# Layer 3's scores in two PSUM banks instead of four, and the second transpose of the other stream in its own bank ring

### What does this kernel compute?

```python
# layer 0, second branch
xn2 = _ln(x, ln2_w, ln2_b)
sx2 = _token_shift(xn2, state[:, i0])
xk = xn2 + sx2 * ffn_maa_k
xr = xn2 + sx2 * ffn_maa_r
rr = jax.nn.sigmoid(xr @ ffn_Wr.T)
kk = jnp.square(jax.nn.relu(xk @ ffn_Wk.T))
x = x + rr * (kk @ ffn_Wv.T)
...
# layer 3: latents = what layer 2 gave it as x's counterpart, 16 heads of 16
h = jnp.concatenate([x, latents], axis=1)
q = (latents @ q_w + q_b).reshape(b, k_len, NH, DH)
kv = (h @ kv_w + kv_b).reshape(b, p + k_len, NH, DH, 2)
kmat, v = (kv[..., 0], kv[..., 1])
attn = jnp.einsum('bkhd,bnhd->bhkn', q, kmat) / DH
attn = jnp.where(full_mask[:, None, None, :], attn, -jnp.inf)
attn = jax.nn.softmax(attn.astype(jnp.float32), axis=-1).astype(q.dtype)
attn_out = jnp.einsum('bhkn,bnhd->bkhd', attn, v).reshape(b, k_len, H)
attn_out = attn_out @ out_w + out_b + residual
out = rmsnorm(attn_out, postnorm_w)
out = jax.nn.gelu(out @ mlp_w1 + mlp_b1) @ mlp_w2 + mlp_b2
return out + residual
```

### What does the change do?

Layer 3's scores take banks 0 and 1 in turn, where they took 0, 1, 5 and 6; layer 1 and 2 have used 0 and 1 alone all along. `y_turn2`, which was fixed to bank 7, takes the next bank of stream y's ring (5, 6, 7). In that ring it is bank 7 again that comes next, and the three uses after it (`kk`, `rr`, `kv`) move from banks 7, 5, 6 to 5, 6, 7.

```diff
 XBANKS, YBANKS = [0, 1, 2, 3, 4], [5, 6, 7]
-SRING, TRING, OBANK = {1: [0, 1], 2: [0, 1], 3: [0, 1, 5, 6]}, [2, 3], 4
+SRING, TRING, OBANK = {1: [0, 1], 2: [0, 1], 3: [0, 1]}, [2, 3], 4
 VRING, ATTBANK = [5, 6], 7
...
-FIXED = {"y_bonus": VRING[0], "x_half1": 0, "x_half2": 0, "x_half3": 0, "y_turn2": ATTBANK}
+FIXED = {"y_bonus": VRING[0], "x_half1": 0, "x_half2": 0, "x_half3": 0}
```

### Where does the old version spend its time?

The page is one execution under the profiler, slowest core; times in us unless marked ns, Lnnn a source line. Parts: engine busy times, 40 slices in busy tenths (PEclk is TensorE's granted clock), DMA queues, the critical chain, the costliest instruction groups (busy, mean ns, idle before and its releaser), DMA issues.

```text
span 2512.6 us, 44883 instructions
## 1 busy us (share of the span) xinstructions
PE 2157.2 (86%) x15620; PEld 1479.0 (59%) x15620; DVE 1281.3 (51%) x2611; ACT 1216.8 (48%) x2507; POOL 643.9 (26%) x557
## 2 busy tenths in 40 slices
PE   5588988899888888988898888888988898898877
PEld 3356665565666656665565666656665565666555
DVE  1465455635545465455635545464455636545432
ACT  2254545455454544545445454545545445544443
POOL 3232122312313232132312312232231312312211
PEclk7799999999999999999999999999999999999989
DMA  6000000000000000000000000000000000000000
GB/s 185 9 10 6 18 5 16 3 5 18 5 18 2 14 10 5 18 5 16 3 5 18 6 18 1 14 10 5 18 5 18 1 5 18 6 18 1 5 1 5
DMA packets 82574, 34.76 MB, mean 14 GB/s; under 512 B 61892, under 2 KB 81640, under 8 KB 82408
## 3 DMA queue, kind: packets, MB, share of 16 engines
q1 hardware_dynamic: 80676, 30.85, 4.9%
q10 hardware_dynamic: 1732, 1.27, 0.2%
HBM read 27.91 MB, written 4.19 MB: 13 GB/s over the span
## 4 chain that ended last, share of the span: by engine, by line
issue 43%; PE 35%; POOL 13%; DVE 5%; ACT 3%; POOLq 0%; DVEq 0%; ACTq 0%
PE bank L1094 15%; PE bank L1445 5%; POOL scan L734 3%; POOL Kaug L750 2%; PE bank L1482 2%; PE bank L1362 2%; POOL arena L759 2%; PE bank L1244 2%; POOL b_tok L719 2%; PE bank L1185 1%; POOL x_w L725 1%; PE bank L1396 1%; DVE mx L1727 1%; PE bank L1087 1%; PE bank L1116 1%
## 5 line engine op out<-in xcount | busy, mean ns | idle before, releaser
L759 POOL TENSOR_TENSOR arena<-arena,head 128x512 f32<-128x512 f32 (+1 forms) x128 | 172.4, 1373 | 607.7 <-ACT arena L828 400.2
L957 ACT ACTIVATE probs<-probs 128x512 f32<-128x512 f32 x320 | 201.5, 630 | 261.0 <-DVE probs L1731 260.9
L1727 DVE TENSOR_REDUCE mx<-bank 128x8 f32<-128x512 f32 (+1 forms) x320 | 219.4, 686 | 134.5 <-PE bank L1318 71.1
L1244 PEld LDWEIGHTS bank<-ident,probs 128*128 128x128 f32 x1280 | 143.3, 143 | 195.4 <-issue 141.5
L1244 PE MATMUL bank<-ident,probs 128*128 128x128 f32 x1280 | 207.7, 285 | 56.1 <-ACT probs L957 41.0
L734 POOL TENSOR_TENSOR scan<-scan,rT 128x512 f32<-128x512 f32 x128 | 179.9, 1416 | 226.4 <-DVE scan L1664 226.4
L1731 DVE TENSOR_TENSOR probs<-bank,mx 128x512 f32<-128x512 f32 x320 | 221.3, 692 | 25.8
L828 ACT ACTIVATE probsT<-bank 128x512 f32<-128x512 f32 x320 | 188.6, 589 | 75.1 <-PE bank L1244 73.9
L807 ACT ACT_TABLE_LOAD x131 | 168.1, 1283 | 14.5 <-issue 12.2
L1318 PE MATMUL bank<-Kaug,Qaug 128*128 128x512 f32 x256 | 137.3, 629 | 29.9 <-POOL Kaug L750 17.0
L1027 ACT ACTIVATE arena<-bank,vec 128x256 f32<-128x256 f32 x256 | 107.5, 471 | 103.6 <-PE bank L1094 103.4
(11 more groups left out here) (239 smaller groups left out, 4208.0 us busy)
## 6 DMA issues: line engine op xcount, KB each, us to landing
Kaug<-in_mask_Bx1xSxS_ff SPq DMA_DIRECT2D x64, 128.0 KB, 2.7
x_tok<-in_x SPq DMA_DIRECT2D x16, 256.0 KB, 2.7
ctx_tok<-in_ctx SPq DMA_DIRECT2D x16, 256.0 KB, 2.7
out<-b_tok SPq DMA_DIRECT2D x16, 256.0 KB, 2.2
m_w<-in_L_xattn_mlp_w SPq DMA_DIRECT2D x2, 1024.0 KB
fc_w<-in_L_xattn_fc_w SPq DMA_DIRECT2D x1, 1024.0 KB
proj_w<-in_L_xattn_proj_w SPq DMA_DIRECT2D x1, 1024.0 KB
crow<-in_ctx SPq DMA_DIRECT2D x32, 4.0 KB
```

The source lines that it names most:

```text
L759: pool.tensor_tensor(block_keys(layer, p, c, of_pair), src[:, :, None, :].to_broadcast(shape), head4[:, None, :, None].to_broadcast(shape) ...
L957: act.activation(slot, slot, ACT.Exp).then_inc(sig[f"exp{layer}"], 1)
L1244: ins = pe.transpose(bank("T", layer, n)[:, m * P:(m + 1) * P], probs[n % 3][:, m * P:(m + 1) * P], ident[:])
L1727: dve.tensor_reduce(top, scores, AX, ALU.max).then_inc(sig["vector_step_x"], own_x.one())
```

### How long did it take before?

| what | value |
|---|---|
| time, median of 3 (lowest to highest) | 2509.95 us (2508.76 to 2515.36) |
| the profiled execution's own time | 2514.28 us |
| its span | 2512.6 us |
| mean granted clock of TensorE | 0.972 |
| PE busy | 2157.2 us (86%) |
| DVE busy | 1281.3 us (51%) |
| ACT busy | 1216.8 us (48%) |
| POOL busy | 643.9 us (26%) |
| PE idle time put down to nothing but issue, share of the chain that ended last | 43% |

### What happened to the run time?

Change in run time: +2.6%.

The kernel takes 2576.57 us (median of 4 runs, 2568.80 to 2586.55) against 2509.36 us of the kernel before, timed beside it: the ratio is 1.0263, with a 95% interval of 1.0244 to 1.0282, so about 66 us are lost. The prediction was 2561 us with a range of 2542 to 2574; the sign was right, and the loss was larger than the range allows.

The account below looks back on a forecast made before the run. No engine is full in layer 3's attention; the loop between TensorE, writing score pairs, and VectorE, draining them, bounds it. 16 tiles losing about 3.2 us each give 51 us, so 2561 us, range 2542 to 2574.

Parts of the forecast that it names:

- That layer 3's attention becomes a serial loop: Layer 3's attention: with two banks a pair can't start before VectorE has drained both steps before; 4.2 us each pair.
- The price of one turn, 4.2 us, three turns to the seventh step: Layer 3's attention: 1.46 us to the first reduction plus 2.74 us for VectorE's two steps; seventh step 3.3 us later.
- the sum: Layer 3's attention over all tiles: 16 x 3.2 = 51 us lost.
- That TensorE's transposes and value products fit into VectorE's 2.7 us and add nothing: Layer 3's attention: TensorE's other work between score pairs fits into the time of VectorE's two steps; no added time.
- That nothing behind the attention takes it up: Behind layer 3's attention: exponential, copy, output projection, norm and MLP wait in series, so each tile loses about 3.2 us.
- That the other stream's transposes and the three uses behind them cost nothing: Stream y's second transposes and three later uses change banks that are long free; no cost and no gain.

### Why the loss was forecast, and why it came out larger than the range

The main cause of the measured loss is the loop between TensorE and VectorE over two score banks: a pair of scores can only be written when VectorE has drained both steps of the pair before. In the attention it costs 3.68 us in each of 16 tiles, 59 us; with the clock kept up, the kernel with this loop took 2562.24 us, 49 more than the kernel before timed beside it (2513.05). A second cause on top, which the prediction didn't have, is that TensorE's clock falls after the new wait; in the attention it costs 0.76 us per tile, 12 us, and the time went from 2562.24 to 2576.57. Cutting the score banks alone gave 2577.59 us, the same as the whole change within the noise.

- **That layer 3's attention becomes a serial loop: right.** From the first to the seventh score step a tile took 9.27 us before and 13.71 on average after, and TensorE now waits for VectorE's drain, 2.85 us before the second pair.
- **The price of one turn, 4.2 us, three turns to the seventh step: a little small.** With TensorE kept busy during the first wait by transposes that nobody reads, so that the clock stayed at 1.00, the turns took 4.26, 4.25 and 4.44 us, together 12.95 instead of 12.6. The turn had been priced by VectorE's first pair and up to the end of its last operation. TensorE starts 2.80 us after the first reduction, not 2.74, and the last turn is 0.18 us longer: in the fifth and sixth step VectorE's difference begins about 0.81 us after its reduction, and in the first pair 0.73. A distance of 0.81 us could be read in the trace before. What lengthens it was not tested; the program has VectorE wait for a transpose there from the fourth step on, but in the last tile, with the same waits, the distance stays at 0.71 to 0.73. Besides, three turns of 4.2 us put the seventh step 3.3 us later, and the sum took 3.2 per tile. The three turns are underpriced by 0.35 us per tile, about 6 us in all, and the rounding by another 2.
- **That TensorE's transposes and value products fit into VectorE's 2.7 us and add nothing: this step failed.** It was put at nothing without a look at the clock. They fit at the full clock: with the wait filled, every pair waited for VectorE alone. But after the idle 2.85 us the granted clock was 0.64 over the second pair and the work behind it; four transposes took 1.06 us instead of 0.60, and the third pair started 0.4 us after its banks were free. In other tiles the clock fell earlier and the second pair's scores were slow themselves (14.07 us from first to seventh step at a clock of 0.76). Filling that one wait with transposes that nobody reads brought the time from 2576.57 to 2562.24 us, although it adds work.
- **That nothing behind the attention takes it up: right for the most part.** The exponential still began 1.53 us after the seventh reduction. From tile to tile the period grew from 150.2 to 154.1 us, 3.9 us where the attention grew by 4.3 (tiles two to fifteen). With the wait filled it was 3.3 of 3.7, and with the score banks alone cut 4.2 of 4.3. What gives the difference back between the seventh step and the next tile was not tested.
- **That the other stream's transposes and the three uses behind them cost nothing: right.** Moved alone they gave 2511.22 us, ratio 0.9994 (0.9981 to 1.0007).

The forecast sum was 16 x 3.2 = 51 us. By the runs it is 16 x (12.95 - 9.27) = 59 us for the loop and 16 x (13.71 - 12.95) = 12 us for the clock, 71 us in the attention, of which about 66 stand in the time. The 2562.24 us with the wait filled lie at the forecast 2561, so without the fallen clock the time would have been in the range. That it would have been so close is luck, as two errors cancel: the loop cost 8 us more in the attention than the sum has, and some 10 us came back elsewhere (59 us in the attention, 49 in the time).

That the clock can fall after a wait could be seen in the trace of the kernel before. There TensorE waits 15 times, in the other stream's scan, 1.82 or 1.83 us for GpSimd, and behind all 15 the granted clock falls to its lower level. In the kernel after, a wait of this length stands there 13 times, and the clock falls behind one of them. One such wait and the 3 us behind it, first before and then after the change:

```profile
486.55 1.08 PE L1198 MATMUL bank<-scan,pick 128*32 128x256 f32 x8 [1.83 <-POOL scan L734]
486.55:489.55 3.00, 3.00 (x16) 1.39 (x16) 2.88 (x4) 1.32 (x4) 1.56 (x2) 0.51 0.04 2
...
490.25 0.64 PE L1198 MATMUL bank<-scan,pick 128*32 128x256 f32 x8 [1.83 <-POOL scan L734]
490.25:493.25 3.00, 3.00 (x38) 2.00 (x39) 2.97 (x4) 1.92 (x5) 1.66 (x2) 1.00 0.11 6
```

The second and fourth lines give each engine's busy time in the stretch, with its number of instructions; the third number from the end is TensorE's granted clock, 0.51 and 1.00.

What the clock did in this kernel is in line with the Trainium skill, page "TensorE: Matmul & The Clock Gate", section "What's actually happening", by which the clock is gated by how busy the engine has lately been; here it was 1.00 before the wait of 2.85 us and 0.64 behind it. The lower of the two levels is 1.2 GHz, the upper 2.4, and a stretch of 0.64 is a mixture of both.

### What carries over to other kernels?

Where a producer writes a pair and waits for both buffers, two buffers make a serial loop: price it as the producer's time plus the consumer's, each measured from the release of one to the release of the other and for a later turn of the loop, not only for the first. A new wait on TensorE can have two prices, its own length and slower work behind it; look for the granted clock after similar waits elsewhere in the same trace before calling the work behind it free. Here that trace had a wait of 1.8 us with the lower clock behind it, 15 times out of 15. A third buffer can take the loop away in every tile and still leave the clock's part: with three banks six tiles lost about 0.05 us and ten lost 1.3 to 2.9 us.

### What did the hardware show that was not expected?

- Added work made the kernel faster: 16 idle-time transposes per tile (1.97 us) saved 14 us in all, and the granted clock stayed at 1.00 in layer 3's attention of all 16 tiles.
- The same wait does not always have the same consequence. With three score banks TensorE waited 1.52 us at the same place in two tiles; in one the clock stayed at 1.00 and eight score products took 1.09 us, in the other they took 1.98. Nor did the wait of 1.82 or 1.83 us in the other stream's scan: the clock fell behind it 15 times out of 15 before the change and once out of 13 after it.
- Waits of 0.95 to 1.13 us before the three pairs, with the filling in place (1.04 to 1.24 in the last tile), left the clock at 1.00 in every tile.
